# Row norms of a graph table taken piece by piece on ScalarE, with first session sums between the stretches of the scaling

### What does this kernel compute?

```python
g = (emb + A @ emb + A @ (A @ emb)) / 3         # A: 450000 weighted edges, 37501 nodes, 128 wide
hidden = g[items]                               # 1024 sessions of 50 items
seq_hidden = take_along_axis(hidden, alias)     # [1024, 50, 128]
sess = seq_hidden.sum(axis=1)
q = sess @ Wq.T + bq;  k = seq_hidden @ Wk.T + bk;  v = seq_hidden @ Wv.T + bv
w = softmax(einsum("bd,bld->bl", q, k) / sqrt(128))
select = 12 * normalize(einsum("bl,bld->bd", w, v))
scores = select @ normalize(g).T                # normalize(x) = x / max(|x|, 1e-12), [1024, 37501]
```

### What does the change do?

ScalarE squares each block of a piece of the table right after it has issued that piece's store in the second layer, one block an instruction, with the row sums written by the same instruction; the chunked squares and VectorE's reductions after the layer are gone. The pieces are cut anew, so the last one holds 5 bins (10 blocks) and not 19 (38 blocks); both layers use the same pieces. The scaling's 21 turns run as three stretches of seven, and the sums of the first group's parts 0, 1 and 2 come after the first, second and third stretch; the wait for the last transposes moves behind all five parts.

```diff
--- before.py
+++ after.py
@@ -47,7 +47,7 @@
 LOW_BINS = 74
 BIN_SHIFT = 24
 LAST_KEY = float(2 ** 23)
-PIECES = ((129, BINS), (111, 129), (92, 111), (LOW_BINS + 1, 92), (0, 18), (18, 37), (37, 56), (56, LOW_BINS + 1))
+PIECES = ((122, BINS), (97, 122), (LOW_BINS + 1, 97), (0, 22), (22, 43), (43, 60), (60, 70), (70, LOW_BINS + 1))
 
 
 QUARTER = 4
@@ -87,6 +87,9 @@
 
 NORM_BLOCKS = 7
 NORM_CHUNKS = BLOCKS // NORM_BLOCKS
+NORM_STRETCHES = 3
+NORM_STRETCH = NORM_CHUNKS // 2 // NORM_STRETCHES
+assert NORM_STRETCH * NORM_STRETCHES * 2 == NORM_CHUNKS
 
 
 
@@ -262,8 +265,9 @@
 
         emb_part = side[:, 0:EMB_BLOCKS * DIM].rearrange("p (j d) -> p j d", d=DIM)
         NW = NORM_BLOCKS * DIM
-        squares = [side[:, k * NW:(k + 1) * NW].rearrange("p (j d) -> p j d", d=DIM) for k in range(2)]
-        normed = [side[:, (2 + k) * NW:(3 + k) * NW].rearrange("p (j d) -> p j d", d=DIM) for k in range(2)]
+        squares = side[:, 2 * NW:3072].rearrange("p (j d) -> p j d", d=DIM)
+        SQUARES = (3072 - 2 * NW) // DIM
+        normed = [side[:, k * NW:(k + 1) * NW].rearrange("p (j d) -> p j d", d=DIM) for k in range(2)]
         row_scale = work[:, (PARTS + 1) * PART * DIM:(PARTS + 1) * PART * DIM + BLOCKS]
         out_stage = [side[:, k * SCORE_COLS:(k + 1) * SCORE_COLS] for k in range(SCORE_SLOTS)]
         sess_sum, part_sum, turned, q_t, select = (
@@ -395,8 +399,7 @@
         emb_in = sem("emb_in")
         emb_added = sem("emb_added")
         g_written = sem("g_written")
-        squared = [sem(f"squared{k}") for k in range(2)]
-        summed = [sem(f"summed{k}") for k in range(2)]
+        squared = sem("squared")
         rooted = sem("rooted")
         norm_step = sem("norm_step")
         normalized = [sem(f"normalized{k}") for k in range(2)]
@@ -903,10 +906,19 @@
                         for k in range(len(PIECES) - 1)] + [TURNS]
 
             def store_pieces(y, stored_in, stored):
+                blocks_squared = 0
                 for k, turns in enumerate(turns_of):
                     act.wait_ge(folded[y][3], turns)
                     blocks = piece_of(y, k)
                     act.dma_start(stored_in[:, blocks, :], table_b[:, blocks, :]).then_inc(stored, 16)
+                    if y == 0:
+                        continue
+                    for j in range(2 * PIECES[k][0], 2 * PIECES[k][1]):
+
+                        wait_past(act, squared, blocks_squared - SQUARES + 1)
+                        act.activation(squares[:, blocks_squared % SQUARES, :], table_b[:, j, :], ACT.Square,
+                                       accum_out=row_scale[:, j:j + 1]).then_inc(squared, 1)
+                        blocks_squared += 1
 
             store_pieces(0, h1_v, h1_written)
 
@@ -921,17 +933,7 @@
 
             act.wait_ge(emb_added, EMB_TURNS)
             store_pieces(1, g_v, g_written)
-            act.wait_ge(folded[1][3], TURNS)
-
-            @each_turn(act, NORM_CHUNKS // 2)
-            def _(i):
-                for k in range(2):
-
-                    wait_past(act, summed[k], i)
-                    blocks = bass.ds(i * (2 * NORM_BLOCKS) + k * NORM_BLOCKS, NORM_BLOCKS)
-                    act.activation(squares[k], table_b[:, blocks, :], ACT.Square).then_inc(squared[k], 1)
-            for k in range(2):
-                act.wait_ge(summed[k], NORM_CHUNKS // 2)
+            act.wait_ge(squared, BLOCKS)
             act.activation(row_scale, row_scale, ACT.Sqrt).then_inc(rooted, 1)
 
 
@@ -1404,12 +1406,6 @@
 
 
 
-            @each_turn(dve, NORM_CHUNKS // 2)
-            def _(i):
-                for k in range(2):
-                    dve.wait_ge(squared[k], i + 1)
-                    dve.tensor_reduce(row_scale[:, bass.ds(i * (2 * NORM_BLOCKS) + k * NORM_BLOCKS, NORM_BLOCKS)],
-                                      squares[k], AX.X, ALU.add).then_inc(summed[k], 1)
             dve.wait_ge(rooted, 1)
             dve.tensor_scalar(row_scale, row_scale, EPS * (LAYERS + 1), None, ALU.max).then_inc(norm_step, 1)
             dve.wait_ge(norm_step, 1)
@@ -1417,8 +1413,7 @@
             dve.wait_ge(norm_step, 2)
 
 
-            @each_turn(dve, NORM_CHUNKS // 2)
-            def _(i):
+            def normalize(i):
                 for k in range(2):
 
                     wait_past(dve, g_turned[k], i)
@@ -1426,10 +1421,6 @@
                     dve.tensor_tensor(normed[k], table_b[:, blocks, :],
                                       row_scale[:, blocks][:, :, None].to_broadcast([P, NORM_BLOCKS, DIM]),
                                       ALU.mult).then_inc(normalized[k], 1)
-
-            for k in range(2):
-                dve.wait_ge(g_turned[k], NORM_CHUNKS // 2)
-
 
             ATT_STEPS = 3 * PARTS + 2 * (PARTS - 1) + 7
 
@@ -1510,8 +1501,14 @@
                     attend(g + 1, 1 - parity, step, n)
 
             step, n = steps_of(0)
+            normalize(0)
             for x in range(PARTS):
+                if x < NORM_STRETCHES:
+                    with dve.Fori(max(1, x * NORM_STRETCH), (x + 1) * NORM_STRETCH) as i:
+                        normalize(i)
                 add_part(0, 0, x, step)
+            for k in range(2):
+                dve.wait_ge(g_turned[k], NORM_CHUNKS // 2)
             attend(0, 0, step, n)
             all_groups(dve, scores_of)
```

### What did one profiled run look like?

How to read it: one execution, slowest core, us unless ns; L and a number is a source line. 1 busy time by engine, 2 the same in 40 slices (tenths; PEclk the granted TensorE clock), 3 DMA queues, 4 the chain that set the end, 5 groups by cost and what they waited for, 6 DMA issues and landing times.

```text
span 11571.8 us, 127488 instructions
## 1 busy us (share of the span) xinstructions
PE 6398.9 (55%) x33706; PEld 5636.8 (49%) x33706; DVE 7844.8 (68%) x18035; ACT 1291.1 (11%) x1188; POOL 7677.8 (66%) x8024
## 2 busy tenths in 40 slices
PE   3011555556555555555555555555555555555588
PEld 3011555555555555555545555555555555555344
DVE  9999999898997555555555555555555555555754
ACT  2433222222220000000000000000000000000434
POOL 0001777777777777777777777777777777777553
PEclk9855777777777777777777777777777777777799
DMA  0000222222222222222222222222222222322376
GB/s 20 0 0 20 54 54 54 53 54 53 53 54 63 62 62 62 61 61 62 62 62 58 58 58 58 59 58 58 58 58 59 58 58 58 95 71 54 121 261 253
DMA packets 801874, 763.19 MB, mean 66 GB/s; under 512 B 520979, under 2 KB 634260, under 8 KB 801430
## 3 DMA queue, kind: packets, MB, share of 16 engines
q0 software_dynamic: 256512, 525.85, 18.0%
q1 hardware_dynamic: 468050, 190.76, 5.8%
q10 hardware_dynamic: 77124, 44.34, 1.3%
HBM read 562.34 MB, written 198.00 MB: 66 GB/s over the span
## 4 chain that ended last, share of the span: by engine, by line
POOL 42%; issue 21%; PE 15%; DMA 11%; DVE 10%; ACT 0%; POOLq 0%; DVEq 0%; ACTq 0%; SPq 0%
POOL room L559 40%; PE banks L660 12%; DMA room<-h_table,edges 6%; DMA room<-in_emb,edges 5%; POOL room L582 2%; DVE table L1172 2%; DVE table L1169 2%; DVE table L1203 1%; DVE table L1206 1%; PE banks L739 1%; DVE table L1191 1%; DVE room L1469 1%; DVE room L1471 1%; PE banks L602 0%; DVE table L1315 0%
## 5 line engine op out<-in xcount | busy, mean ns | idle before, releaser
L660 PE MATMUL banks<-room 128*128 128x128 f32 x30464 | 5514.8, 355 | 4137.4 <-DMA room<-h_table,edges 2040.2
L660 PEld LDWEIGHTS banks<-room 128*128 128x128 f32 x30464 | 5085.2, 261 | 4566.7 <-DMA room<-in_emb,edges 1990.3
L1315 DVE TENSOR_TENSOR table<-table,banks 128x256 f32 x7616 | 3131.5, 411 | 3318.5 <-PE banks L660 3285.9
L559 POOL DMA_INDIRECT room<-in_emb,edges x3808 | 3659.3, 961 | 2264.4 <-DMA tile_place<-tile_places 1104.5
L559 POOL DMA_INDIRECT room<-h_table,edges x3808 | 3620.5, 951 | 1177.3 <-issue 1037.7
L1290 DVE TENSOR_SCALAR room<-row_f,edges 128x256 f32<-128x256 f32 x7616 | 3157.5, 415 | 13.2 <-DMA h_table<-table 9.9
L582 POOL DMA_INDIRECT room<-g_table,room x400 | 396.8, 992 | 333.2 <-PE banks L721 195.3
L932 ACT ACTIVATE room<-table 128x896 f32 (+1 forms) x42 | 39.8, 949 | 4804.9 <-DVE table L1315 4796.4
L739 PE MATMUL banks<-table,room 128*128 (+1 forms) x1184 | 540.4, 611 | 23.6 <-ACT room L969 22.6
L623 PE MATMUL banks<-ident,table 128*128 128x128 f32 x208 | 48.8, 424 | 779.4 <-DVE table L1175 771.5
L623 PEld LDWEIGHTS banks<-ident,table 128*128 128x128 f32 x208 | 40.9, 223 | 785.6 <-issue 454.2
(11 more groups left out here) (190 smaller groups left out, 2662.6 us busy)
## 6 DMA issues: line engine op xcount, KB each, us to landing
out_scores<-room SPq DMA_DIRECT2D x288, 512.0 KB, 3.1
room<-in_emb,edges POOLq DMA_INDIRECT x3808
room<-h_table,edges POOLq DMA_INDIRECT x3808
room<-in_emb SPq DMA_DIRECT2D x98, 192.0 KB, 2.6
edges<-sorted_edges SPq DMA_DIRECT2D x952, 12.0 KB
tile_place<-tile_places SPq DMA_DIRECT2D x952, 0.0 KB
h_table<-table ACTq DMA_DIRECT2D x4, 2432.0 KB, 10.5
g_table<-table ACTq DMA_DIRECT2D x4, 2432.0 KB, 11.6
```

Source lines behind the costliest of these rows:

```text
L559: pool.indirect_dma_start(rows[:, q % 4 * QUARTER + t, :], None, source, bass.IndirectOffsetOnAxis(edges[q // 2][:, at:at + 1], 0),).then_ ...
L660: last = pe.matmul(product_ps(q, t)[:, h * DIM:(h + 1) * DIM], places[:, (q % 2) * QUARTER + t, h * P:(h + 1) * P], rows[:, q % 4 * QUARTE ...
L1315: dve.tensor_tensor(into, into, product_ps(q, t), ALU.add).then_inc(folds[y] if t < QUARTER - 1 else folded[y][q % 4], 1)
```

### What were the times without the change?

| what | value |
|---|---|
| time, median of 3 runs | 11567.76 us (11565.37 to 11589.62) |
| profiled execution, own time | 11573.55 us |
| profiled execution, span of the trace | 11571.8 us |
| VectorE busy | 7844.8 us (68%) |
| GpSimd busy | 7677.8 us (66%) |
| TensorE busy | 6398.9 us (55%) |
| ScalarE busy | 1291.1 us (11%) |

### What was expected?

The prediction took the serial stretch after the second layer's last fold, ScalarE's squares and VectorE's work, to set the time, provided the gathers keep up. 11567.8 - 43 - 4 gave about 11521 us, range 11509 to 11534.

### Faster or slower?

Change in run time: -0.41%.

| | before | after |
|---|---|---|
| time, median | 11568.0 us (11565.37 to 11589.62) | 11521.79 us (11518.8 to 11538.76) |
| profiled execution, own time | 11573.55 us | 11538.76 us |
| profiled execution, span of the trace | 11571.8 us | 11537.0 us |

The ratio is 0.9959, 95% interval 0.9946 to 0.9972: the kernel became 46 us faster. The profiled execution after is the longest of its kernel, 17 us above the median, so places in the two traces are not compared with each other, but lengths of stretches, each counted from its own start.

The account below looks back on a forecast made before the run.

Parts of the forecast that it names:

- the 49.6 us from the first square to the load of the root's table: Serial stretch after the second layer's last fold: falls from 49.6 to 4.9 us, about 44.7 us saved.
- Ten blocks: Blocks left behind the second layer's last fold: square with sum costs 283 + 204 ns each, 4.9 us for ten.
- the gathers must keep up: After the second layer: fifty gathers, 1.25 us apart, start about 6 us sooner; fifth part lands near 10801, sum ends near 10804.
- The first layer's end: Smaller last piece shortens the first gather's 17.35 us wait on the table's store; 4 us taken, an estimate.
- VectorE's other work is the same, in another order: After the second layer: VectorE's work besides the squares' reductions stays the same, only reordered; no time of its own was given.
- What follows the fifth sum: Attention, gathers of later groups and scores hang on the fifth sum's end and move with it.
- The collision of gathers and stores: Eight groups' shifted gathers and score stores collide, each turn grows 7 us, 56 us in all, ending near 11577 us; slower 0.02.
- 43 + 4 us: Gains subtracted from 11567.8 us: 43 us for the stretch after the second layer, 4 us for the first layer's end.
- 1.7 us (44.7 - 43): Stretch after the second layer: squares give about 44.7 us by calculation, but only 43 us was taken.

### Why was the prediction right?

The main cause is that the squares and row sums left the serial stretch behind the second layer, where nothing else ran that the end depended on. With that part alone the kernel took 11535.16 us against 11570.71 us, 35.6 of the 46 to 47 us. The rest is the smaller last piece: with it as well, in the old order, the kernel took 11523.36 us. Times are medians; the lengths are from each kernel's trace:

| kernel | time faster than before | last store of layer 1 to next gather | last store of layer 2 to fifth sum |
|---|---|---|---|
| before | | 10.5 us | 119.0 us |
| squares alone | 35.6 us | 10.4 us | 83.1 us |
| pieces alone | 3.7 us, not clear of noise | 4.4 us | 119.2 us |
| squares and new order, old pieces | 32.2 us | 10.4 us | 84.3 us |
| squares and new pieces, old order | 47.4 us | 4.4 us | 75.4 us |
| the change | 46.2 us | 4.4 us | 76.8 us |

Point by point:

- That the 49.6 us from the first square to the load of the root's table shrink to ten blocks' worth was right. Ten blocks were priced at 283 + 204 ns each, 4.9 us, and took 3.0: in a row of such squares the accumulator's read overlaps its own square and the next one, and a block costs 0.29 us.
- That the gathers must keep up, and that VectorE and the fifth part's rows meet at about the same time, was right; which comes last was not said. It was the rows, by 2.4 us. The first gather started 6.5 us sooner against its store (6 had been taken), but the fifty took 68.2 us from the first start to the last landing. At 1.25 us from one to the next and 2.4 us for the landing they make 63.7; slow issues, up to 1.83 us for 0.95, added the other 4.4.
- The first layer's end was taken as 4 us, an estimate, and gave 6.1 us in the trace. The medians don't show it by itself: with the pieces alone the gain of 3.7 us is not clear of the noise.
- "VectorE's other work is the same, in another order" holds for the instructions and not for their time. With the squares moved and the old order kept, the scaling took 54.7 and 55.2 us to the first sum, against 52.2 before, because VectorE waited for TensorE's transposes nearly every turn. In the change this and the wait for the rows took back 2.0 + 2.4 us of the 46.6 us saved on squares and sums, so that 42.2 us arrived for 43 predicted.
- The prediction gave the order no price of its own, and it earns nothing. With the order put back the kernel took 11523.36 us, the same within the noise, and the stretch was 1.4 us shorter. With the old pieces the new order made the kernel 3.4 us slower (11538.56 us for 11535.16), 1.2 us of it in the stretch; where the rest lies is open.
- What follows the fifth sum was said to move along with it. From that sum's end to the end of the span the traces show 723.4 us before, 718.7 after, and 721.5 to 726.2 in the other four kernels, so no gain beyond this scatter was lost there.
- The collision of gathers and stores that was to make the kernel slower didn't come about.

The forecast of 11521 us for 11521.79 is closer than its parts deserve, and that is luck: 43 + 4 us stood for 42.2 + 6.1 in the traces and 46.2 in the medians. Squares that were too dear by 1.9 us and a first layer that was taken 2.1 us too low made up for the slower scaling, which had no term in the sum, and for the late rows, for which 1.7 us (44.7 - 43) had been allowed.

The parts are not additive. The small last piece saves 6 us at the first layer's end in every trace that has it. At the second layer's end it saves nothing while all squares wait for the last fold (119.2 for 119.0 us), and 7.5 to 7.7 us once each piece brings its own squares: 28 blocks fewer at 0.29 us are 8.1 us.

### What carries over to other kernels?

Look for whole-array passes in a stretch where one engine waits for another in turn, and hand them out piece by piece to an engine that idles while the pieces become final; here 11% busy ScalarE took 294 squares with no change in the layer's pace. Then cut the last piece small, since its store and its work are all that is left behind the last result. Reordering work on the engine that sets a stretch gains only if it fills idle time there; count the idle time first: here it was 1.1 us, a wait for the last transposes, and the new order gained nothing.

### What did the runs show of the hardware?

A 128x128 square with its row sum took 293 ns (median), and its accumulator read 187 ns, yet a row of them advanced by 0.29 us a block, as the read overlapped both its own square and the next. The Trainium skill, "ScalarE: Activation LUTs", section "What ACT_TABLE_LOAD costs", gives 186 ns + 0.833 ns per element for an ACTIVATE with immediate scale and bias; an estimate by it is 293 ns for 128 elements, and the trace agrees.

The issue of a gather, 0.94 us as a rule, took up to 1.87 us while VectorE scaled the table. In the kernel before, the timeline of GpSimd where the scaling begins (10783.51 us):

```profile
10784.54 0.95 POOL L582 DMA_INDIRECT room<-g_table,room  x1 [0.30 <-issue]
...
10787.04 1.62 POOL L582 DMA_INDIRECT room<-g_table,room  x1 [0.30 <-issue]
10788.96 1.18 POOL L582 DMA_INDIRECT room<-g_table,room  x1 [0.30 <-issue]
...
10795.44 1.85 POOL L582 DMA_INDIRECT room<-g_table,room  x1 [0.30 <-issue]
```

In this stretch the slow ones come only once VectorE multiplies two operands from on-chip memory; beside the reductions before that, from the first gather at 10742.06 us on, no issue took over 1.0 us. The Trainium skill, "GPSIMD Engine Reference", section "Specifications", says that GpSimd's interfaces to that memory are shared with VectorE, with contention when an instruction there has two such inputs. The rows agree in time; no run isolated it.
